# Sixteen-head attentions of a four-layer decoder: the first unit's transposes issued between the third and the fourth unit's scores

### What does this kernel compute?

```python
def _L2_xattn_ref(q, k, v, Wq, bq, Wk, bk, Wv, bv, Wo, bo):
    qh = _split_heads(q @ Wq + bq)          # (b, 16 heads, 128 tokens, 8)
    kh = _split_heads(k @ Wk + bk)
    vh = _split_heads(v @ Wv + bv)
    scale = 1.0 / jnp.sqrt(jnp.asarray(HEAD_DIM, qh.dtype))
    att = jnp.einsum('bhqd,bhkd->bhqk', qh, kh) * scale
    att = jax.nn.softmax(att, axis=-1)
    out = jnp.einsum('bhqk,bhkd->bhqd', att, vh)
    b, h, n, dh = out.shape
    out = out.transpose(0, 2, 1, 3).reshape(b, n, h * dh)
    return out @ Wo + bo
```

### What does the change do?

In the four attentions with 16 heads TensorE issues the transposes of unit 0 before the scores of unit 3 instead of after them. VectorE copies its half of unit 0's transposes ahead of the maximum of unit 3. ScalarE copies its half of unit 0 ahead of the SBUF exponentials of unit 2, that of unit 1 ahead of unit 3's exponentials. The number and the shapes of the instructions stay.

```diff
@@ TensorE, attention(p)
                 scores(p, 0)
                 scores(p, 1)
                 scores(p, 2)
+                transposes(p, 0)
                 scores(p, 3)
-                transposes(p, 0)
                 transposes(p, 1)
                 product(p, 0)
                 transposes(p, 2)
@@ ScalarE, attention(p)
                 from_sbuf(0).then_inc(exp_ready.sem, 1)
                 from_psum(0)
-                for m in range(1, UNITS):
-                    from_psum(m)
-                    from_sbuf(m).then_inc(exp_ready.sem, 1)
-                    if m == 2:
-                        copies(0)
-                for m in range(1, UNITS):
-                    copies(m)
+                from_psum(1)
+                from_sbuf(1).then_inc(exp_ready.sem, 1)
+                from_psum(2)
+                copies(0)
+                from_sbuf(2).then_inc(exp_ready.sem, 1)
+                copies(1)
+                from_psum(3)
+                from_sbuf(3).then_inc(exp_ready.sem, 1)
+                copies(2)
+                copies(3)
                 act.wait_ge(pv_psum.sem, pv_psum.at(p, UNITS - 1))
@@ VectorE, attention(p)
-                for m in range(UNITS):
-                    softmax_inputs(p, m)
+                for m in range(UNITS - 1):
+                    softmax_inputs(p, m)
 
                 for m in range(UNITS):
+                    if m == 1:
+                        softmax_inputs(p, UNITS - 1)
                     if m >= 2:
                         dve.wait_ge(pv_psum.sem, pv_psum.at(p, m - 2))
```

### Where does the old version spend its time?

How to read it: one execution, slowest core, us unless ns; L and a number is a source line. 1 busy time by engine, 2 the same in 40 slices (tenths; PEclk the granted TensorE clock), 3 DMA queues, 4 the chain that set the end, 5 groups by cost and what they waited for, 6 DMA issues and landing times.

```text
span 302.4 us, 5010 instructions; the slowest of 8 cores (285.0 to 302.4 us)
## 1 busy us (share of the span) xinstructions
PE 260.1 (86%) x1825; PEld 197.8 (65%) x1825; DVE 178.4 (59%) x536; ACT 164.7 (54%) x391; POOL 64.0 (21%) x64
## 2 busy tenths in 40 slices
PE   1889989987999999998969989989999799577692
PEld 1756673666875997464959755558887578376482
DVE  2468447666488525664465464745554798996333
ACT  3777457676568743474586605837257436420450
POOL 2000049400555200000000008000001554990000
PEclk9999999999988888887676888877868889759979
DMA  6999700000000003000000000100000000000000
GB/s 158 324 309 267 257 3 0 2 0 2 0 0 2 2 1 107 0 2 2 0 0 0 1 2 0 55 17 0 2 1 0 1 2 0 1 2 0 1 0 17
DMA packets 3872, 11.67 MB, mean 39 GB/s; under 512 B 772, under 2 KB 1924, under 8 KB 3464
## 3 DMA queue, kind: packets, MB, share of 16 engines
q1 hardware_dynamic: 3560, 11.25, 12.2%
q10 hardware_dynamic: 288, 0.11, 0.1%
HBM read 11.22 MB, written 0.13 MB: 38 GB/s over the span
## 4 chain that ended last, share of the span: by engine, by line
PE 50%; issue 20%; DVE 14%; ACT 7%; POOL 5%; DVEq 2%; DMA 1%; POOLq 0%; ACTq 0%
PE PSA L593 8%; PE PSA L676 7%; PE PSA L873 3%; PE PSA L738 2%; PE PSA L727 2%; ACT L1208 2%; DVE MX L1615 2%; PE PSA L885 2%; PE PSA L1028 1%; PE PSA L984 1%; PE PSA L891 1%; PE PSA L1109 1%; PE PSA L1093 1%; PE PSA L747 1%; PE PSA L604 1%
## 5 line engine op out<-in xcount | busy, mean ns | idle before, releaser
L593 PE MATMUL PSA<-ONES 128*128 128x128 f32 x394 | 60.6, 315 | 0.0
L593 PEld LDWEIGHTS PSA<-ONES 128*128 128x128 f32 x394 | 58.4, 231 | 1.3 <-issue 0.8
L676 PE MATMUL PSA<-KM,QN 128*128 128x512 f32 x64 | 33.6, 655 | 2.1 <-ACT SOME L1289 0.9
L1208 ACT ACT_TABLE_LOAD x26 | 33.4, 1283 | 2.1 <-PEq L2274 1.7
L1235 ACT ACTIVATE PH<-PSA,MX 128x128 f32<-128x128 f32 x64 | 18.3, 369 | 8.0 <-DVE MX L1615 7.6
L676 PEld LDWEIGHTS PSA<-KM,QN 128*128 128x128 f32 x64 | 12.2, 205 | 15.5 <-issue 9.2
L1615 DVE TENSOR_REDUCE MX<-PSA 128x8 f32<-128x1024 f32 x12 | 14.7, 1223 | 8.1 <-PE PSA L676 5.8
L727 PE MATMUL PSA<-K,PH 128*128 128x128 f32 x128 | 17.8, 292 | 0.0
L727 PEld LDWEIGHTS PSA<-K,PH 128*128 128x128 f32 x128 | 15.3, 149 | 3.8 <-issue 2.8
L1213 ACT ACTIVATE VEPS<-MV,EPS 128x2 f32<-128x2 f32 x13 | 3.8, 294 | 25.6 <-DVE MV L1560 25.6
L1638 DVE COPY PT<-PSA 128x512 f32<-128x512 f32 x16 | 10.6, 686 | 5.8 <-PE PSA L727 5.8
(11 more groups left out here) (360 smaller groups left out, 550.1 us busy)
## 6 DMA issues: line engine op xcount, KB each, us to landing
W<-in_w SPq DMA_DIRECT2D x1, 2048.0 KB, 18.4
W<-in_w SPq DMA_DIRECT2D x1, 1412.0 KB, 25.5
ROWS<-in_rows SPq DMA_DIRECT2D x1, 1260.0 KB, 13.9
W<-in_w SPq DMA_DIRECT2D x2, 512.0 KB, 23.9
W<-in_w SPq DMA_DIRECT2D x2, 448.0 KB, 16.2
W<-in_w SPq DMA_DIRECT2D x1, 768.0 KB, 10.1
W<-in_w SPq DMA_DIRECT2D x3, 256.0 KB, 22.7
V<-in_conv SPq DMA_DIRECT2D x1, 768.0 KB
```

Of the source, the lines that this page charges most:

```text
L593: pe.matmul(bank[:, 0:P], ONES[:], ONES[:], start=True, stop=True)
L676: return pe.matmul(banks[n], QN[:, n, tok(i)], KM[:, i, 4 * h:4 * h + 4].rearrange("p r t -> p (r t)"), start=p != "L1x", stop=p != "L0a", ...
L1208: act.activation(TABLES[:, k:k + 1], ONES[:, 0:1], func)
```

### How fast was the old version?

| | before |
|---|---|
| time, median of 3 | 304.95 us (304.3 to 308.53) |
| profiled execution, its own time | 304.21 us |
| its span on the slowest core (core 5) | 302.4 us |
| spans of the 8 cores | 286.8, 286.9, 285.0, 287.9, 299.6, 302.4, 288.0, 285.7 us |
| mean granted TensorE clock of the 8 cores | 0.960, 0.960, 0.966, 0.961, 0.877, 0.858, 0.967, 0.966 |
| busy on core 5: TensorE | 260.1 us (86%) |
| VectorE | 178.4 us (59%) |
| ScalarE | 164.7 us (54%) |
| GpSimd | 64.0 us (21%) |
| chain of work that ended last | PE 50%, issue 20%, DVE 14%, ACT 7%, POOL 5% |

### What was expected?

The prediction took TensorE to set the pace in the four attentions; 0.7 us in L0x plus 3 x 0.4 made 1.9 us less, of which 1.6 was expected to arrive: 303.3 us, range 301.2 to 305.2.

### What happened to the run time?

The kernel needs nearly the same time, 0.45% less.

| | before | after |
|---|---|---|
| time, median | 304.31 us (303.68 to 308.53, 20 runs) | 301.91 us (300.02 to 310.94, 20 runs) |
| ratio to before | | 0.9955, 95% interval 0.9934 to 0.9976 |
| profiled execution, its own time | 304.21 us | 300.49 us |
| span of its slowest core | 302.4 us (core 5) | 298.7 us (core 7) |
| spans of cores 0 to 7 | 286.8, 286.9, 285.0, 287.9, 299.6, 302.4, 288.0, 285.7 | 287.6, 284.4, 282.2, 287.5, 283.7, 285.0, 298.6, 298.7 |

The kernel is faster by 0.45%, 1.4 us (interval 0.7 to 2.0 us; 1 - 0.9955 of 304.3). The medians over all runs lie 2.4 us apart; the ratio leaves out the executions in which one die ended clearly behind the other, and so rests on 4 of the 20 runs after. The instructions of the profiled pair are the same in number (TensorE x1825 on both pages).

The account below looks back on a forecast made before the run.

Parts of the forecast that it names:

- Two idle stretches go: Four attentions: product 0's wait for VectorE's copy (0.55 us in L0x, 1.4 in all) and unit 3's scores' wait (0.32) vanish.
- L0x saves 0.7 us and unit 3's exponentials become the limit: In L0x the last transposes may start at about 56.8 us instead of 57.47, held then by unit 3's exponentials.
- the delay of the scores of unit 3: In L0x these scores end about 0.8 us later: 1.09 us of transposes less the gap they fill.
- The others save 0.4 us each: In the other three attentions the removed wait is 0.4 to 0.5 us each, estimated from matmul and weight-load records.
- VectorE's copy of unit 1 takes 0.1 us back: This copy, now behind unit 3's subtraction at about product 1's time, may take back 0.1 us.
- Sum 1.9 us, of which 1.6 arrive: Whole kernel: 0.7 + 3 x 0.4 = 1.9 us less; most reaches the end, 1.6 us expected, giving 303.3 us.
- The slightly lower clock: On core 5 the busier TensorE may get a slightly lower clock, taking some gain back; no separate size given.
- The way to the other side: Late unit 3 scores make product 1 and last transposes wait 0.4 us longer per attention; 306.5 us, no separate chance given.

### Why the time fell by about as much as forecast

The forecast was 1.6 us less, 303.3 us; measured were 1.4 us less by the ratio (0.9955, interval 0.9934 to 0.9976) and a median of 301.91 us, 2.4 us less than the 304.31 before. The main cause of the gain: in each of the four attentions TensorE goes through the same instructions with hardly a stop, since VectorE's and ScalarE's copies are ready when a product wants them and unit 0's transposes fill the wait ahead of unit 3's scores. From the first scores to the first transpose of the sums the four took 66.4 us before and 63.6 after on the cores that set the end, 2.7 us less. TensorE's idle time in them fell from 1.8 to 0.1 us; the rest is records that now overlap.

- **Two idle stretches go: right.** The forecast named the wait of product 0 for VectorE's copy and the gap ahead of unit 3's scores. The products' wait for that copy was 1.4 us in the four attentions and is 0.0. With VectorE's order alone put back it was 5.0 us, the four stretches took 69.4 us against 66.4 before, and the median was 306.57 us (5 runs, no interval) beside 304.44 before: the new order of VectorE is needed.
- **L0x saves 0.7 us and unit 3's exponentials become the limit: mis-sized, and the limit was another.** It saved 1.05 (14.73 to 13.68). The step that failed is the delay of the scores of unit 3: forecast 0.8 us (1.09 us of transposes less a gap of 0.32), measured 0.39 from the start of the attention, and 0.30 for unit 3's maximum (+8.00 to +8.30). The gap was 0.48 by the clock of the stretch, as the transposes began 5.50 us behind the first scores and the scores of unit 3 had begun at 5.98; and one unit of transposes took 0.87 us until the next scores began, since the last matmul record of a group reaches over the first of the next. So the exponentials ended at 11.3 us instead of at the forecast 11.8, and TensorE, coming from product 1 without a stop, started the last transposes at 11.5: its own queue was the limit, and the exponentials had 0.2 us to spare.
- **The others save 0.4 us each: too low for two of three.** L0a saved 0.67; L1x and L2x saved 0.42 and 0.57 at a granted clock of 0.81, 0.73 and 1.02 at 1.00. The forecast's wait in L2x had been read on a core whose clock had fallen. There TensorE's own work is longer, VectorE's and ScalarE's isn't, so less of the copy was exposed: 0.16 us ahead of product 0's second half by the matmul record in L2x, against 0.55 on a core at 1.00.
- **VectorE's copy of unit 1 takes 0.1 us back: it took nothing.** In L0x it ended at 55.31 us, and product 1 ran in one piece from 55.38.
- **Sum 1.9 us, of which 1.6 arrive: too low.** The stretches gave 2.7, 0.8 more than forecast. Of them 1.4 arrived by the ratio and 2.4 by the medians, so 1.3 or 0.3 us were lost where the forecast took off 0.3. By the ratio two errors of opposite sign met, and that was luck. The forecast of 303.3 us also started from 304.95, the median of three runs, where 20 runs gave 304.31. The slightly lower clock that it feared isn't in the profiled pair: 0.858 on the slowest core before, 0.861 after.
- **ScalarE's order: left out.** The forecast spoke of VectorE's copies alone. With ScalarE's order alone put back the kernel took 1.003 of the time before (interval 1.0017 to 1.0044): product 1 then waits 3.0 us in the four attentions for ScalarE's copy of unit 1, which stands behind unit 3's exponentials. The gain needs this part too.
- **TensorE's order: needed for most of the gain in the stretches.** Without it, with both copy orders kept, they took 65.8 us, 0.5 less than before instead of 2.7: the wait moves from product 0 to product 1, 0.45 us in L0x where it had been 0.55. The whole kernel took 0.9974 of the time before (0.9962 to 0.9987), which by its interval can't be told from the whole change.
- **The way to the other side: not taken.** The forecast gave as its strongest rival that product 1 and the last transposes would wait longer than product 0 did, 0.4 us per attention, 306.5 us. Its direction, not its size, came out with ScalarE's order put back: product 1 waited 0.77 us in L0x where product 0 had waited 0.55, but the four stretches grew by 0.1 us each in the mean.

Where the whole kernel departs from the stretches, the granted clock outside them has a part. Between the profiled cores that ended last, before and after, 3.7 us of span went: 2.7 in the four stretches, 1.2 between the end of L1x's and the start of L2x's, where nothing was changed, and the other parts together grew by 0.2. In that part TensorE's clock falls to 0.50 (its lower level, 1.2 GHz) for a while, and for how long differs. In the kernel before, cores 5 and 4:

```profile
140.00:150.00 10.00, 9.66 (x43) 7.99 (x43) 4.39 (x19) 4.99 (x13) 0.00 (x0) 0.60 0.01 2
```

```profile
140.00:150.00 10.00, 9.02 (x54) 7.35 (x54) 5.60 (x22) 6.66 (x17) 0.00 (x0) 0.81 0.01 2
```

Core 5 was at 0.50 from about 141.3 to 147.5 us, core 4 stayed at 0.81, and core 5 took 45.9 us for this part against 43.8, 2.2 us more (rounded from 45.94 and 43.78). The cores that ended last after had 44.8 and 44.7 us there.

Such differences are as large as the gain, and the kernel ends with the slowest of 8 cores. In 20 of the 21 executions of the kernel after whose cores are on record this core took 298.2 to 300.6 us at a mean clock of 0.853 to 0.861 in 14, 301.6 at 0.855 in 2, and 302.3 to 302.5 at 0.848 or 0.849 in 4; in the one left it was at 0.793 and took 309.1. In 18 runs before it was 302.1 to 303.1 at 0.854 to 0.865 in 17, and 304.9 at 0.848 in one. With the change in L0a and L0x alone it was below 299.5 in 6 of 8 runs and 303.2 to 303.5 at 0.849 in 2. So a slowest core at 0.848 or 0.849 was 2 to 4 us longer than the others, and this came more often after. No trace of such a core was kept, so that it is one more or one longer fall to 0.50 is an argument and not shown; and whether the earlier arrival of the work causes it, or the number of runs is too small, stays open.

The median over all cores with a mean clock between 0.84 and 0.90 is 297.9 us after; for the kernel before it is 301.4 in one set of 18 runs and 300.6 in another set of 11. The 2.6 to 3.5 us between them fit the 2.7 of the stretches no closer than the two sets agree.

### What carries over to other kernels?

When a wait is taken from one engine's queue, look up what stands behind the same event in the other queues: here the transposes feed copies on two engines, and with one engine's copy left behind the late maximum, whichever of the two it was, the whole gain was lost. Filling a producer's wait with work that is ready costs only what exceeds the wait; the delay of the rest is the difference of starting times, not the sum of record durations. Size a gap at the granted clock of the core that ends last, and judge a change of one per cent by the stretch that it touches: that repeats within 0.03 us where whole runs scatter by 4.

### What was not expected of the hardware?

The granted clock differs between cores of one die in the same stretch. In the kernel before, from 100 to 110 us, cores 4 and 6 (of one die, with the same program; a row holds the window, its length, the busy us of PE, PEld, DVE, ACT and POOL with their count of instructions, then granted clock, DMA share and GB/s):

```profile
100.00:110.00 10.00, 10.00 (x99) 8.97 (x96) 4.24 (x7) 6.27 (x15) 1.90 (x1) 0.81 0.01 2
```

```profile
100.00:110.00 10.00, 10.00 (x110) 9.19 (x109) 3.47 (x7) 6.61 (x13) 1.14 (x1) 1.00 0.01 2
```

Both show TensorE busy all the time, one with 99 matmuls at 0.81 and one with 110 at 1.00. The Trainium skill, "TensorE: Matmul & The Clock Gate", section "Seeing it yourself", warning on the peak-current limiter, describes a state of 13/16 of the clock that takes a whole die once three of its cores run dense matmuls. The value agrees with the 0.81 here; the extent doesn't: cores 4 and 5 were at 0.81 and cores 6 and 7 at 1.00, and the measurement decides. In no execution on record did the mean clocks of cores 0 and 1, 2 and 3, 4 and 5 or 6 and 7 lie more than 0.04 apart, while the two pairs of one die often lay 0.05 and more apart.

An unchanged stretch isn't of constant length on such cores either: from the end of L1x's to the start of L2x's stretch the cores at 0.81 took 43.8 and 45.9 us before, 44.8 and 44.7 after (before, core 4: 181.94 - 138.16; core 5: 183.25 - 137.31). The difference of the first two goes with the 6 us that core 5 spent at 0.50 and core 4 didn't.
